# Local stage of a fused convolution network: eight residual tiles summed during the sweep, statistics by fours, columns by twos

**Trace summary.** The page is one execution under the profiler, slowest core; times in us unless marked ns, Lnnn a source line. Parts: engine busy times, 40 slices in busy tenths (PEclk is TensorE's granted clock), DMA queues, the critical chain, the costliest instruction groups (busy, mean ns, idle before and its releaser), DMA issues. The chain is left out here.

```text
span 3040.3 us, 71840 instructions
## 1 busy us (share of the span) xinstructions
PE 2674.9 (88%) x25712; PEld 2413.2 (79%) x25712; DVE 2114.8 (70%) x5168; ACT 1361.7 (45%) x2113; POOL 310.3 (10%) x879
## 2 busy tenths in 40 slices
PE   5878879999999999927978898886999999999990
PEld 3666669999999999923457676765999999999990
DVE  7888857776667667768017888886677776777674
ACT  3777742246642222236545666653224663222220
POOL 1112110000000002136000010101000000000252
PEclk9899989999999999968989999997999999999995
DMA  4333320000000000079345978878000000000299
GB/s 92 84 84 83 97 114 0 0 0 0 0 0 0 0 0 0 0 210 241 55 43 72 114 98 107 105 86 132 3 0 0 0 0 0 0 0 0 35 151 165
DMA packets 735623, 164.91 MB, mean 54 GB/s; under 512 B 728208, under 2 KB 728848, under 8 KB 730640
## 3 DMA queue, kind: packets, MB, share of 16 engines
q1 hardware_dynamic: 608640, 132.08, 25.3%
q10 hardware_dynamic: 126864, 31.19, 6.2%
HBM read 96.13 MB, written 67.11 MB: 54 GB/s over the span
## 5 line engine op out<-in xcount | busy, mean ns | idle before, releaser
L275 PE MATMUL L_conv<-L_x_hi,L_w_hi 128*128 128x248 f32 (+2 forms) x5040 | 1209.8, 278 | 34.8 <-DVE L_w_lo L238 29.2
L275 PE MATMUL L_conv<-L_x_hi,L_w_lo 128*128 128x248 f32 (+2 forms) x5040 | 1203.4, 278 | 0.0
L158 ACT ACTIVATE L_row_b<-S,L_bias 128x256 f32 (+1 forms) x1008 | 513.5, 510 | 1078.2 <-DVE L_x_hi L216 1067.7
L275 PEld LDWEIGHTS L_conv<-L_x_hi,L_w_hi 128*128 128x128 f32 x5040 | 954.3, 189 | 35.4 <-issue 29.3
L275 PEld LDWEIGHTS L_conv<-L_x_hi,L_w_lo 128*128 128x128 f32 x5040 | 955.6, 190 | 0.0
L226 DVE SCALAR_TENSOR_TENSOR S<-L_conv,L_neg_bias,L_row_b 128x256 f32 x1008 | 487.6, 484 | 454.9 <-PE L_conv L280 454.9
L280 PE MATMUL L_conv<-L_x_lo,L_w_hi 128*128 128x248 f32 (+2 forms) x5040 | 745.0, 278 | 0.0
L280 PEld LDWEIGHTS L_conv<-L_x_lo,L_w_hi 128*128 128x128 f32 x5040 | 656.2, 190 | 0.0
L218 DVE TENSOR_TENSOR L_x_lo<-S,L_x_hi 128x256 fp32r<-128x256 f32 x1016 | 432.4, 426 | 34.7
L216 DVE TENSOR_SCALAR L_x_hi<-S 128x256 fp32r (+1 forms) x1016 | 301.0, 296 | 41.4 <-PEq L47 6.2
L611 PE MATMUL dc_conv<-dc_xz_hi,dc_w_hi 128*128 128x512 f32 x384 | 169.9, 442 | 6.5 <-DVE dc_w_lo L738 6.5
(11 more groups left out here) (202 smaller groups left out, 2905.3 us busy)
## 6 DMA issues: line engine op xcount, KB each, us to landing
dc_raw<-x SPq DMA_DIRECT2D x32, 512.0 KB, 6.7
x_scratch<-dc_raw SPq DMA_DIRECT2D x16, 1024.0 KB, 7.4
at_res<-x_scratch SPq DMA_DIRECT2D x32, 512.0 KB, 11.7
x_scratch<-at_res SPq DMA_DIRECT2D x64, 256.0 KB, 5.8
fs_buf<-x_scratch SPq DMA_DIRECT2D x32, 512.0 KB, 6.7
sh_G<-x_scratch ACTq DMA_DIRECT2D x56, 256.0 KB, 5.9
out<-fs_buf SPq DMA_DIRECT2D x32, 256.0 KB, 3.7
out<-fs_buf ACTq DMA_DIRECT2D x32, 256.0 KB, 4.8
```

The source lines that it names most:

```text
L158: nc.scalar.activation(row_b[p][:, :, :], line(k, at_step(k, i), p), ACT.Identity, bias=bias[:, k:k + 1]).then_inc(row_b_ready[p], 1)
L275: nc.tensor.matmul(out[:, to, :], w[:, k, s * P:(s + 1) * P], x_hi[p][:, at, :], start=(s == PADJ and n == 0), stop=False)
```

**Old kernel.**

| | before |
|---|---|
| time, median of 3 runs | 3036.43 us (3036.27 to 3038.09) |
| the profiled execution | 3042.1 us, span 3040.3 us |
| PE / PEld busy | 2674.9 us (88%) / 2413.2 us (79%) |
| DVE / ACT / POOL busy | 2114.8 (70%) / 1361.7 (45%) / 310.3 us (10%) |
| sweeps: three groups of 5040 passes | 278 ns each |
| end of the last sweep: three half-steps of 15 passes, by VectorE's L226 (1299.93 to 1305.05 us) | 1.71 us each |
| taps: 256 passes of 128x128 by 256, L1038 | 90.6 us busy, 436 ns each; shortest 379 ns |
| HBM read, written | 96.13 MB, 67.11 MB |

**Task.**

```python
x = x + dynamic_conv(_gn(x), ...)       # 3x3, a mix of four experts
x = x + scnn(_gn(x), ...)               # four sweeps: down, up, right, left
x = x + linear_attention(_gn(x), ...)   # with a depthwise 3x3 (lepe) of the same input
x = x + scnn(_gn(x), ...)               # four sweeps again
...
# one sweep; w is [C, C, 9]
def step(prev, row):
    new = row + jax.nn.relu(_conv1d(prev, w, b))
    return (new, new)
...
def _gn(v, G=32, eps=1e-05):
    g = v.reshape(B_, G, C_ // G, H_, W_)
    m = jnp.mean(g, axis=(2, 3, 4), keepdims=True)
    s = jnp.var(g, axis=(2, 3, 4), keepdims=True)
    return ((g - m) / jnp.sqrt(s + eps)).reshape(v.shape)
...
# attention's local part: the image is a reshape of the tokens, with its first axis the rows
lepe = lax.conv_general_dilated(vimg, lepe_w, (1, 1), 'SAME', feature_group_count=c)
```

**Change tried.**

- Last sweep: the ring has eight tiles instead of five. GpSimd adds columns 8 to 63 of all eight in pieces of 256 cells, VectorE takes the statistics of each piece behind a half-step. For the space the sweeps' weights have two slots instead of four, loaded as they come free, and the taps' bands a ring of three slots of eight columns instead of all 64.
- Statistics: the small operations and the inverse root are done for four samples at a time.
- Normalisation of the first batches is split between ScalarE and VectorE, by columns. The first pass starts when columns 0 to 15 of eight samples are there. Samples 8 to 11 are normalised by ScalarE in quarters during the passes, 12 to 15 by VectorE, from the last column backwards.
- The passes take two columns at a time: both whole tiles, then the 64x64 tiles of both. The second pass runs from column 63 down to 0.
- x2 in DRAM has the layout of the tiles, so a partition stores 8 KB in one run. Attention's loads of it are rewritten, and its residual comes in four transfers instead of two.

```diff
+SLOTS = 2
...
+            load_sweep_weights(sp, weights, w_blocks, 0)
+            load_biases(sp, weights, biases)
+            load_sweep_weights(sp, weights, w_blocks, 1)
+            final.preload(sp)
+            for k in range(2, 4):
+                for p in range(2):
+                    sp.wait_ge(conv_done[p], (k - 1) * STEPS)
+                load_sweep_weights(sp, weights, w_blocks, k)
+            final.early_sync(sp)
...
+            high_weights(2)
...
+            high_weights(3)
...
+GROUP = 8
+GROUPS = W // GROUP
+BAND_SLOTS = 3
...
+    def load(self, eng, g):
+        part, u = slice(g * GROUP, (g + 1) * GROUP), g % BAND_SLOTS
+        eng.dma_start(self.band0[:, u, :, :], self.source0[:, part, :]).then_inc(self.loaded[u], 16)
+        eng.dma_start(self.band1[:, u, :, :], self.source1[:, part, :]).then_inc(self.loaded[u], 16)
...
+RING = 8
+TURNED_COLUMNS = 8
+EARLY = ((48, 64), (32, 48), (16, 32), (TURNED_COLUMNS, 16))
+CELLS = 256
+STATS = sum(J * (last - first) // CELLS for first, last in EARLY) + 1
+def pieces_of(first, last):
+    rows = CELLS // (last - first)
+    return [(n, slice(at, at + rows)) for n in range(RING) for at in range(0, J, rows)]
...
     def early_pool(self, pool, split_done):
         for n in range(RING):
             pool.wait_ge(self.x1_in[n], 16)
-        for g in (3, 2, 1):
-            for n in range(RING):
-                for half in range(2):
-                    split_done(STEPS - g * QUARTER + n, half)
-                    self.add_quarter(self.nc.gpsimd, n, g, slice(half * J // 2, (half + 1) * J // 2)).then_inc(self.quarter_summed, 1)
+        for first, last in EARLY:
+            for i, (n, rows) in enumerate(pieces_of(first, last)):
+                split_done(STEPS - first + i // 2, i % 2)
+                self.add_piece(self.nc.gpsimd, n, rows, slice(first, last)).then_inc(self.piece_summed, 1)
...
+        at, summed, stats = 0, 0, 0
+        for first, last in EARLY:
+            ready = STEPS - first + 1
+            if at < ready:
+                several(at, ready)
+            pieces = pieces_of(first, last)
+            per_sample = len(pieces) // RING
+            for i, (n, rows) in enumerate(pieces):
+                step(3, ready + i // 2, i % 2)
+                summed += 1
+                dve.wait_ge(self.piece_summed, summed)
+                self.piece_stats(n, stats + i % per_sample, rows, slice(first, last)).then_inc(self.early_stats, 1)
+            stats += per_sample
+            at = ready + len(pieces) // 2
...
+BATCH = 4
+BATCHES = B // BATCH
+FIRST = W // 4
+STATS_AT = {30: 2, 54: 3}
+LATE_NORM = 45
...
+    def order(p):
+        return range(0, W, 2) if p == 0 else range(W - 2, -1, -2)
...
+            def store(n):
                 sp.wait_ge(x2_ready, n + 1)
-                if n >= 2 and n - 2 + RING < B:
-                    sp.wait_ge(x2_stored[(n - 2) % RING], 32 * ((n - 2) // RING + 1))
-                    sp.wait_ge(normed, n - 1)
-                    shared.load_residual(sp, n - 2 + RING)
-                for q in range(2):
-                    sp.dma_start(x2[n].rearrange("c (i q) w -> q c i w", q=2)[q],
-                                 xr[n % RING][q * HALF:(q + 1) * HALF, :, :]).then_inc(x2_stored[n % RING], 16)
-            sp.wait_ge(normed, B)
+                sp.dma_start(x2[n].rearrange("p (i w) -> p i w", w=W), xr[n % RING]).then_inc(x2_stored[n % RING], 16)
+            def load_behind(n):
+                sp.wait_ge(x2_stored[n % RING], 16)
+                shared.load_residual(sp, n)
+            for n in batch(0):
+                store(n)
+            sp.wait_ge(normed_dve, 2)
+            for i, n in enumerate(batch(2)):
+                if i < 2:
+                    sp.wait_ge(normed_act, BATCH + i + 1)
+                load_behind(n)
+            for n in batch(1):
+                store(n)
+            for i, n in enumerate(batch(3)):
+                sp.wait_ge(normed_dve, 2 + BATCH + i + 1)
+                load_behind(n)
+            for n in range(2 * BATCH, B):
...
+            def late_piece(i):
+                quarter, n = 3 - i // BATCH, 2 * BATCH + i % BATCH
+                normalise(n, slice(quarter * FIRST, (quarter + 1) * FIRST))
...
+            act.wait_ge(affine_ready, 1)
+            for n in batch(0):
+                normalise(n, first_columns)
+            for n in range(2):
+                normalise(n, other_columns)
+            act.wait_ge(lb_in, 16)
+            pieces = iter(range(4 * BATCH))
+            for w in order(0):
                 keep(0, w)
-                later, early = divmod(w - NORM_LAG, GROUP_EVERY)
-                if early == 0 and 0 <= later < NB:
-                    normalise(NB + later)
-            for w in range(W):
+                keep(0, w + 1)
+                if w + 1 >= LATE_NORM:
+                    act.wait_ge(affine_ready, 3)
+                    late_piece(next(pieces))
+                g = w // GROUP
+                if w % GROUP == GROUP - 2 and g + BAND_SLOTS < GROUPS:
+                    bands.load(act, g + BAND_SLOTS)
+            for w in order(1):
                 keep(1, w)
+                keep(1, w + 1)
+                for i in pieces:
+                    late_piece(i)
+                    break
+                g = w // GROUP
+                if w % GROUP == 0 and g - BAND_SLOTS >= 0:
+                    bands.load(act, g - BAND_SLOTS)
...
+            def two_columns(p, w):
+                whole_tile(p, w)
+                whole_tile(p, w + 1)
+                quarter_tiles(p, w)
+                quarter_tiles(p, w + 1)
+            pe.wait_ge(avg_in, 16)
+            group(0)
+            group(1)
+            for w in order(0):
+                if w == 0:
+                    pe.wait_ge(normed_act, BATCH)
+                    pe.wait_ge(normed_dve, 2 + BATCH)
+                if w == FIRST:
+                    pe.wait_ge(normed_act, BATCH + 2)
+                    pe.wait_ge(normed_dve, 2 + 2 * BATCH)
+                if w % GROUP == 0:
+                    bands.wait(pe, 0, w // GROUP)
+                if w in STATS_AT:
+                    group(STATS_AT[w])
+                two_columns(0, w)
+            for w in order(1):
+                if w == W - 2:
+                    pe.wait_ge(normed_dve, 2 + 3 * BATCH)
+                if w == W - FIRST - 2:
+                    pe.wait_ge(normed_dve, 2 + 4 * BATCH)
+                if (w + 2) % FIRST == 0:
+                    pe.wait_ge(normed_act, BATCH + 2 + BATCH * ((W - 2 - w) // FIRST + 1))
+                if w % GROUP == GROUP - 2:
+                    bands.wait(pe, 1, w // GROUP)
+                two_columns(1, w)
...
+            def early_front(n):
+                cols = slice(0, TURNED_COLUMNS)
+                shared.add_piece(nc.vector, n, slice(0, J), cols).then_inc(x2_ready, 1)
+                dve.wait_ge(x2_ready, n + 1)
+                return chain.mark(shared.piece_stats(n, STATS - 1, slice(0, J), cols))
...
+            def middle(b, mark, stats):
                 chain.wait_for(mark)
                 chain.carry(pause)
-                chain.step(nc.vector.bn_aggr(mv, stats))
-                chain.step(nc.vector.tensor_tensor(sq, mv[:, 0:1], mv[:, 0:1], ALU.mult))
-                nc.vector.tensor_copy(me[:, 0:1], mv[:, 0:1])
-                nc.vector.tensor_tensor(me[:, 1:2], sq, mv[:, 1:2], ALU.add).then_inc(me_ready, 1)
-            def variance(n):
-                dve.wait_ge(group_done, n + 1)
-                chain.step(nc.vector.tensor_copy(gs[n % 2], group_ps[:, 2 * n:2 * n + 2]))
-                chain.step(nc.vector.tensor_tensor(sq, gs[n % 2][:, 0:1], gs[n % 2][:, 0:1], ALU.mult))
-                chain.step(nc.vector.scalar_tensor_tensor(out=var, in0=gs[n % 2][:, 1:2], scalar=GN_EPS, in1=sq, op0=ALU.add, op1=ALU.subtract))
+                for i, n in enumerate(batch(b)):
+                    last = chain.mark(nc.vector.bn_aggr(mv[:, i, :], stats(n)))
+                chain.wait_for(last)
...
+            dve.wait_ge(shared.early_stats, RING * (STATS - 1))
+            for n in batch(0):
+                mark = early_front(n)
+            middle(0, mark, early)
+            for n in batch(1):
+                mark = early_front(n)
+            variance(0)
+            middle(1, mark, early)
+            shift(0)
+            variance(1)
+            for n in range(2, BATCH):
+                normalise(n, other_columns)
+            shift(1)
+            for n in batch(1):
+                normalise(n, first_columns)
+            for n in batch(1):
+                normalise(n, other_columns)
+            for n in batch(2):
+                mark = front(n)
+            middle(2, mark, late)
+            for i, n in enumerate(batch(3)):
+                mark = front(n)
+                if i == 0:
+                    variance(2)
+                if i == 1:
+                    shift(2)
+            middle(3, mark, late)
```

(179 more changed lines are left out.)

119 lines of the change are left out of this document (47 added, 72 removed).

**After the run.** The kernel now needs 2.4% less time.

| | before | after |
|---|---|---|
| time, median of 4 runs each | 3036.35 us (3034.30 to 3038.09) | 2962.02 us (2959.49 to 2968.20) |
| ratio, 95% interval | | 0.9756 (0.9743 to 0.9769) |
| the profiled execution | 3042.1 us, span 3040.3 us | 2959.49 us, span 2957.7 us |

A forecast was written before the change was run, and what follows sets the result against it. Two gaps in TensorE's work, before the taps and inside each column, were taken to bound the local stage. Minus 52.5, minus 22 and plus 5 us sum to minus 69.5 us: 2967 us, range 2950 to 2988 us.

The forecast's parts named there:

- The head: Local stage before the first tap: taps start near 1334.5 us instead of at 1387.1, minus 52.5 us.
- The taps: Tap passes by twos: half of about 0.34 us lost per column to tile-size changes, over 128 columns, minus 22 us.
- The charge for transfers: Local stage: loading batch three before the second pass, and streaming bands, put at plus 5 us.
- Sweeps unchanged: Last sweep: 56 statistics of about 0.36 us fit into VectorE's pauses, so no change in time.
- The case for a slower kernel: Sweep: VectorE's 56 waits for GpSimd, at 1.3 us each, cost 73 us; kernel 3040 us; chance of slower 0.03.
- Attention unchanged: Attention, after the local stage: taken as taking the same time, no term in the sum.

**Why the prediction was right, and the one step that missed.**

**The main cause.** The kernel went from 3036.35 to 2962.02 us because TensorE's idle time in the local stage shrank in two places, ahead of the first tap and between the taps: the stage took 237.9 us before and 163.2 us after. 52.2 us of the 74.7 are the head (the first tap comes 23.9 us behind the sweep instead of 76.1), 22.4 us are the taps.

**The head: forecast 52.5 us, measured 52.2.** The prediction counted the instructions that would be left ahead of the first tap: eight adds and statistics of half size, and quarter normalisations. It put the first scale near 1326 us and the first tap at 1334.5; they came at 1325.1 and 1334.8. Two parts carry it. With the sum of samples 4 to 7 put back behind the sweep, the first tap came 20.2 us later and the kernel took 2983.5 us. With the statistics back to one sample at a time, the first tap came 22.7 us later. In the trace of that second run most samples cost a round trip of 4.9 us each through TensorE and GpSimd. Its kernel took 2975.3 us, so only part of the 22.7 us showed in the whole: 13.3 us by the medians, 8.5 us by the ratio, with an interval that overlaps with that of the change. The remaining 9 us of the head (taking 20.2 and 22.7 as additive, which was not tried) are left to the start on sixteen columns, the split between ScalarE and VectorE, and the 8.4 us for which VectorE waited on a transfer before (line below); no run took these apart.

```profile
DVE sh_own L1069 <- DMA sh_own<-x_scratch: 8.4, 1, 8.4
```

**The taps: forecast 22 us, measured 22.4.** The prediction read the 0.33 and 0.37 us without a weight load, where the passes go from 128x128 to 64x64 tiles or back, as the array draining. The loss by it, 0.34 us of a column's 1.19, came from an estimate of 0.21 us from pass to pass, and half of that was the forecast. After, the gaps have the same length and occur half as often, and two columns take 2.05 us: eight passes at the estimated rate (0.85 us for four) and one such loss make 2.04. With only the order of the passes put back, the stage took 21.4 us longer and the kernel 2984.9 us. That the cause is the change of tile size and not a wait of the second pass for the first's result is read from the trace, and no run varied it: after the change the 64x64 passes of a column follow the whole tile of the other column, and the gap is 0.33 us all the same. The Trainium skill, "TensorEngine Tiling (Array Packing)", section Key Properties, states that changing the tiling mode drains TensorE; by that rule, the trace agrees.

**The charge for transfers: forecast 5 us, measured none.** This step missed. It took the 0.98 share and 274 GB/s of before as a limit that would remain. The change to 8-KB runs lifted it: 374 GB/s in the same 76 us. VectorE waited for no transfer in the stage; the last columns of samples 12 to 15 were normalised at 1400.6 us, 2.9 us ahead of the second pass at 1403.5:

```profile
1398.83 1.79 DVE L1241 TENSOR_SCALAR S<-sh_more,affine 128x512 f32<-128x512 f32 x3
...
1403.53 1.13 PE L1155 MATMUL lp_taps<-S,lp_band 128*128 128x256 f32 x4
```

The worry itself was sound: with x2 back in 256-byte runs the rate was 272 GB/s, VectorE waited 16.1 us for tiles, TensorE stopped for 7.9 and 6.2 us on what hung on them, and the stage took 18.7 us longer. The kernel took 2976.6 us, 9 us above the change by the ratio. The Trainium skill, "DMA: Bandwidth & Descriptors", section Specifications, gives 512 bytes as the smallest transfer that still runs at line rate; the two rates agree with it. So the long runs belong to the gain: without them part of what the early start of the taps wins is given back.

**Sweeps unchanged: right.** The prediction took 56 statistics of 256 elements as fitting into VectorE's pauses. The last sweep ended at 1310.9 us against 1311.0. The case for a slower kernel, VectorE held up by GpSimd's sums at 56 half-steps, did not occur. With four tiles summed early instead of eight, which halves those waits, the sweeps took as long: 878.6 us against 878.7.

**Attention unchanged: the medians fit it.** They moved by what the stage accounts for; the median runs were not traced by stages. Single traces differ: 526.1 us before, 518.4 after, and 510.7 to 520.5 in the runs that undid one part, with the same program or only other loads of it. The miss of 5 us in the total (2967 forecast, 2962 measured) has the size of the charge for transfers that did not fall due.

**What to carry to other kernels.**

A stage that begins with a chain of tiny operations over several engines is shortened by running the chain once for several samples, and by moving the sums and statistics that feed it into the pauses of the stage before; here, undoing either one alone moved the first tap by some 20 us, so they did not stand in for each other, while the kernel's time moved by 8.5 us for the chain and 16 us for the sums by the ratio. Passes of different tile sizes are best grouped: each change of size left about 0.35 us without a weight load, and halving the changes won 0.17 us a column. When such gaps close, the transfers behind them can become the limit: look at the length of their runs, and at which small operations stand in an engine's queue behind an add that may wait for a tile.

**What the runs showed of the hardware that was not expected.**

Attention's time moved by up to 10 us between traces of kernels whose attention is the same program (510.7 us with the statistics of one sample at a time, 520.5 us with four tiles summed behind the sweep). Each kernel has one trace, and executions of one kernel spread as far (the kernel before took 3034.94 to 3046.17 us in seven), so this need not belong to the kernels. The granted clock over attention's first 40 us, by the view of stretches, of the changed kernel, of before and of the kernel with single statistics:

```profile
1474.00:1514.00 40.00, 30.30 (x331) 25.57 (x332) 4.48 (x14) 12.57 (x23) 0.00 (x0) 0.64 0.38 59
```

```profile
1549.00:1589.00 40.00, 29.01 (x412) 24.07 (x413) 5.83 (x15) 16.72 (x29) 0.00 (x0) 0.83 0.77 71
```

```profile
1497.50:1537.50 40.00, 29.18 (x354) 24.43 (x358) 5.14 (x14) 14.58 (x26) 0.00 (x0) 0.73 0.46 68
```

The clock goes between its two levels there, 1.2 and 2.4 GHz, and its mean share differs, although ahead of each of these stretches TensorE ran the taps and then stood about 5.1 us. Over the four kernels with the same attention the order of the clock is that of attention's length: 0.63 with 520.5 us (four tiles summed behind the sweep), 0.64 with 518.4 us (the changed kernel), 0.69 with 517.3 us (columns one at a time) and 0.73 with 510.7 us. Of the 7.7 us between the changed kernel and the last, 2.0 had arisen at the first sum with the residual, 53.7 and 51.7 us behind attention's start. The two kernels with the old loads both had 0.83 there and still took 526.1 us (before) and 517.7 us (x2 in 256-byte runs). So the clock of this stretch is at most a part of the account; the rest stays open.
